# A top-p graph attention kernel: threshold formulas in the root of the probes' ratio, and the place of one pair's sums in the last selection

**Profiler page.** How to read it: one execution, slowest core, us unless ns; L and a number is a source line. 1 busy time by engine, 2 the same in 40 slices (tenths; PEclk the granted TensorE clock), 3 DMA queues, 4 the chain that set the end, 5 groups by cost and what they waited for, 6 DMA issues and landing times.

```text
span 1902.1 us, 36660 instructions
## 1 busy us (share of the span) xinstructions
PE 1559.0 (82%) x11874; PEld 1378.6 (72%) x11874; DVE 1606.9 (84%) x3665; ACT 1326.8 (70%) x1288; POOL 1229.8 (65%) x2194
## 2 busy tenths in 40 slices
PE   5749888888588888898599888898888888889864
PEld 2448877877477787788568777787777777778764
DVE  6489888888889888886747998999999999899977
ACT  5858778777487777777257777777777777678823
POOL 2477776677457677666006777777777777777753
PEclk8879999999799999998799999999999999999987
DMA  2322222222122222222001422322222222222221
GB/s 63 89 72 88 84 76 77 81 82 84 56 71 77 81 80 84 87 88 67 21 1 35 148 83 75 90 82 72 81 83 84 84 84 82 70 90 85 80 68 45
DMA packets 158447, 144.02 MB, mean 76 GB/s; under 512 B 16752, under 2 KB 157168, under 8 KB 158192
## 3 DMA queue, kind: packets, MB, share of 16 engines
q1 hardware_dynamic: 158192, 141.17, 25.1%
HBM read 139.00 MB, written 2.10 MB: 74 GB/s over the span
## 4 chain that ended last, share of the span: by engine, by line
POOLq 34%; issue 26%; DVE 21%; PE 8%; DVEq 8%; POOL 2%; SPq 0%; DMA 0%; ACT 0%; ACTq 0%
POOLq L206 32%; DVE cand L597 8%; DVE win L594 7%; DVEq L665 3%; PE lg L934 2%; PE sacc L953 2%; PE lg L935 2%; DVE cand L624 2%; DVEq L642 2%; DVE top L613 1%; DVEq L598 1%; PE aux L975 1%; DVEq L614 1%; DVE e L766 1%; POOLq L252 1%
## 5 line engine op out<-in xcount | busy, mean ns | idle before, releaser
L420 ACT ACTIVATE junk<-e,stats 128x4096 uint8<-128x4096 f32 x128 | 474.9, 3710 | 120.6 <-POOL stats L251 72.0
L446 ACT ACTIVATE pt<-aux 128x512 f32<-128x512 f32 x512 | 283.7, 595 | 293.8 <-PE aux L975 269.5
L975 PE MATMUL aux<-ident,e 128*128 128x128 f32 x2048 | 326.3, 288 | 173.2 <-ACT pt L446 137.3
L975 PEld LDWEIGHTS aux<-ident,e 128*128 128x128 f32 x2048 | 251.3, 148 | 206.0 <-issue 97.1
L573 DVE TENSOR_SCALAR_CACHE_REDUCE e<-lg 128x1024 f32<-128x1024 f32 x256 | 309.0, 1224 | 67.4 <-PE lg L935 60.4
L597 DVE MAX8 cand<-win 128x8 f32<-128x256 f32 x1040 | 352.7, 411 | 10.0 <-issue 0.4
L594 DVE SCALAR_TENSOR_TENSOR win<-e,stats 128x2048 f32<-128x2048 f32 x128 | 301.5, 2355 | 64.7 <-POOL stats L329 56.3
L953 PE MATMUL sacc<-hE,s_ring 128*128 128x129 f32 x2048 | 295.1, 284 | 37.0 <-DVE xf L756 32.5
L953 PEld LDWEIGHTS sacc<-hE,s_ring 128*128 128x128 f32 x2048 | 271.4, 199 | 49.3 <-DVE xf L756 32.7
L989 PE MATMUL pv<-hE,pt 128*128 128x129 f32 x2048 | 283.7, 284 | 20.0 <-ACT xaE L490 20.0
L766 DVE SCALAR_TENSOR_TENSOR e<-e,sm 128x4096 f32<-128x4096 f32 x65 | 291.6, 4486 | 3.4 <-issue 0.8
(11 more groups left out here) (178 smaller groups left out, 1987.1 us busy)
## 6 DMA issues: line engine op xcount, KB each, us to landing
s_ring<-in_adj_t SPq DMA_DIRECT2D x1024, 128.0 KB, 2.1
e<-in_x SPq DMA_DIRECT2D x4, 512.0 KB, 6.2
out<-e SPq DMA_DIRECT2D x8, 256.0 KB, 2.3
win<-in_u_t SPq DMA_DIRECT2D x4, 64.0 KB, 1.9
ident<-in_ident SPq DMA_DIRECT2D x1, 64.0 KB, 5.8
w<-in_w_tt SPq DMA_DIRECT2D x1, 64.0 KB, 3.7
k_hi<-in_gain SPq DMA_DIRECT2D x1, 64.0 KB, 9.2
k_hi<-in_shift SPq DMA_DIRECT2D x1, 64.0 KB, 5.3
```

Of the source, the lines that this page charges most:

```text
L420: a_(junk[:], ring(s, t)[:], ACT.Sign, bias=m[f"t{n}"][:, v:v + 1], scale=-1.0, accum_out=m[f"g{n}"][:, v:v + 1]).then_inc((g0_ready, g1_r ...
L446: a_(pt[idx % NPT][:], aux[i % 2][:], ACT.Copy).then_inc(tiles_copied, 1)
L975: last = tr(aux[q % 2][:, P * m:P * (m + 1)], buf[:, P * t:P * (t + 1)], ident[:])
```

**Timings so far.**

- time, median of 3 runs: 1903.39 us (1903.31 to 1904.09)
- profiled execution: its own time, its span: 1903.88 us, 1902.1 us
- granted TensorE clock, mean share of full speed: 0.934
- busy: TensorE matmul, VectorE, ScalarE, GpSimd: 1559.0, 1606.9, 1326.8, 1229.8 us
- the same as share of the span: 82%, 84%, 70%, 65%
- masks of whole tiles (`e<-e,sm`), of 64 tiles: 65, 4486 ns each

**Task.**

```
h = relu(layernorm(x));  R = (adj + I) / row sums;  Xf = Xa = h;  Z = 0     # N = 4096 rows, D = 128
for n in range(2):
    q, k = Xa @ W1.T @ W2.T, Xa @ W3.T
    probs = softmax(q @ k.T)                                              # N x N
    keep, in each row, the largest probs until their sum reaches 0.9
    A = kept probs / their sum
    Xf = R @ Xf;  Xa = A @ Xa
    Z = Z + Xf @ U1[n].T + Xa @ U2[n].T
out = x + layernorm(h + Z) * gain + shift
```

**Patch.** In GpSimd's formulas the ratio of the two thresholds is kept as its square root (`root`) and the inverse of that (`iroot`); 2/t0 (`it0`) and the product of slope and t0 (`rise`) are computed after the first threshold (`rise` in step 1 after the second). Gap and rise are half, and the step half, of what they were, which the constants make up for. In exact arithmetic `hi` is the same. In the last pair of each step, the sums of the pair before are read after the first half of the second tile's window, where they were read after the last pair's selection.

```diff
@@ -94,8 +94,8 @@
 
 
 
-        STATS = ("negm", "over", "z", "f", "g0", "g1", "hi", "d", "t0", "t1", "sig", "slope", "bend", "l0", "rd", "mid", "gap",
-                 "sq", "rise", "rt", "rest", "step", "a", "b", "c")
+        STATS = ("negm", "over", "z", "f", "g0", "g1", "hi", "d", "t0", "t1", "sig", "slope", "bend", "l0", "rd", "it0", "gap",
+                 "sq", "rise", "root", "iroot", "rest", "step", "a", "b", "c")
         stats = [sb(f"stats{k}", [P, 2 * len(STATS)]) for k in range(3)]
         stat = [{n: stats[k][:, 2 * i:2 * i + 2] for i, n in enumerate(STATS)} for k in range(3)]
 
@@ -255,16 +255,20 @@
 
                 m = pair_stats(pr)
                 op(ts(m["d"], m["z"], TAIL, None, ALU.mult))
-                op(ts(m["slope"], m["sig"], -SLOPE[s][0] * ZROOT, None, ALU.mult))
+                op(ts(m["slope"], m["sig"], -0.5 * SLOPE[s][0] * ZROOT, None, ALU.mult))
                 if SLOPE[s][1]:
-                    op(ts(m["bend"], m["sig"], -2.0 * SLOPE[s][1] * ZROOT, None, ALU.mult))
+                    op(ts(m["bend"], m["sig"], -SLOPE[s][1] * ZROOT, None, ALU.mult))
+                else:
+                    op(tt(m["rise"], m["slope"], m["t0"], ALU.mult))
                 op(tt(m["rd"], m["d"], NEG1.broadcast_to([P, 2]), ALU.pow))
+                op(ts(m["it0"], m["t0"], 0.5, None, ALU.mult))
+                op(tt(m["it0"], m["it0"], NEG1.broadcast_to([P, 2]), ALU.pow))
 
             def second_threshold(s, pr, v):
 
                 t = 2 * pr + v
                 m = tile_stats(pr, v)
-                t0, t1, a, b, c, l0, slope = (m[n] for n in ("t0", "t1", "a", "b", "c", "l0", "slope"))
+                t0, t1, a, b, l0, slope, root = (m[n] for n in ("t0", "t1", "a", "b", "l0", "slope", "root"))
                 pool.wait_ge(g0_ready, s * T + t + 1)
                 op(ts(a, m["g0"], N + 1e-3, t0, ALU.add, ALU.mult))
                 if SLOPE[s][1]:
@@ -276,33 +280,31 @@
                     op(ts(slope, b, l0, slope, ALU.mult, ALU.add))
                 op(ts(a, l0, m["rd"], 1e-6, ALU.mult, ALU.max))
                 op(tt(a, a, slope, ALU.pow))
-                op(ts(a, a, 0.25, 4.0, ALU.max, ALU.min))
-                ts(t1, a, t0, None, ALU.mult).then_inc(t1_ready, 1)
+                op(ts(root, a, 0.5, 2.0, ALU.max, ALU.min))
+                ts(t1, root, t0, root, ALU.mult, ALU.mult).then_inc(t1_ready, 1)
                 pool.drain()
 
             def after_second(s, pr):
 
                 m = pair_stats(pr)
-                t0, t1, a, b, l0, mid, gap, sq, rise = (m[n] for n in ("t0", "t1", "a", "b", "l0", "mid", "gap", "sq",
-                                                                       "rise"))
-                neg1, half = NEG1.broadcast_to([P, 2]), HALF.broadcast_to([P, 2])
+                a, b, l0, gap, sq, rise, root, iroot, rest = (m[n] for n in ("a", "b", "l0", "gap", "sq", "rise", "root",
+                                                                             "iroot", "rest"))
+                neg1 = NEG1.broadcast_to([P, 2])
+                if SLOPE[s][1]:
+                    op(tt(rise, m["slope"], m["t0"], ALU.mult))
                 op(ts(a, l0, 1e-9, None, ALU.max))
                 op(tt(a, a, neg1, ALU.pow))
-                op(tt(a, a, t0, ALU.mult))
-                op(tt(a, a, m["slope"], ALU.mult))
-                op(ts(a, a, -2.0 * WEIGHT, 4.0 * WEIGHT, ALU.mult, ALU.min))
+                op(tt(a, a, rise, ALU.mult))
+                op(ts(a, a, -2.0 * WEIGHT, 2.0 * WEIGHT, ALU.mult, ALU.min))
                 op(ts(rise, a, 2.0 * WEIGHT, None, ALU.mult))
                 op(tt(a, a, a, ALU.mult))
-                op(tt(b, t0, t1, ALU.mult))
-                op(tt(b, b, half, ALU.pow))
-                op(ts(mid, b, 0.5, None, ALU.mult))
-                op(tt(b, mid, neg1, ALU.pow))
-                op(tt(gap, t1, t0, ALU.subtract))
-                op(tt(gap, gap, b, ALU.mult))
+                op(tt(iroot, root, neg1, ALU.pow))
+                op(tt(gap, root, iroot, ALU.subtract))
                 op(tt(b, gap, gap, ALU.mult))
                 op(tt(sq, a, b, ALU.add))
-                op(tt(m["rt"], t1, neg1, ALU.pow))
-                op(tt(m["rest"], m["d"], l0, ALU.subtract))
+                op(tt(rest, m["d"], l0, ALU.subtract))
+                op(tt(rest, rest, m["it0"], ALU.mult))
+                op(tt(rest, rest, iroot, ALU.mult))
 
             def window_top(s, pr):
 
@@ -314,11 +316,10 @@
                 op(tt(b, b, m["rise"], ALU.add))
                 op(tt(b, b, NEG1.broadcast_to([P, 2]), ALU.pow))
                 op(tt(step, b, m["sq"], ALU.mult))
-                op(tt(a, a, m["mid"], ALU.mult))
                 op(tt(a, m["rest"], a, ALU.subtract))
-                op(tt(a, a, m["rt"], ALU.mult))
+                op(tt(a, a, m["iroot"], ALU.mult))
                 op(ts(b, a, 0.0, 2.0 * SPREAD, ALU.max, ALU.mult))
-                op(ts(a, a, 1.0 - SPREAD, SHIFT, ALU.mult, ALU.add))
+                op(ts(a, a, 1.0 - SPREAD, 2.0 * SHIFT, ALU.mult, ALU.add))
                 op(tt(a, a, b, ALU.add))
                 op(tt(a, a, step, ALU.mult))
                 op(ts(a, a, 0.75, -0.5, ALU.min, ALU.max))
@@ -586,10 +587,10 @@
             OK = flags[0][:, 0:2]
             DONE, LOB, HIB, PAR, Q, B1, B2, B3 = (sm[:, 16 + i:17 + i] for i in range(8))
 
-            def window(s, pr, v, hi):
+            def window(s, pr, v, hi, parts=range(NWC)):
 
                 buf = ring(s, 2 * pr + v)
-                for c in range(NWC):
+                for c in parts:
                     cols = slice(WC * c, WC * (c + 1))
                     op(v_.scalar_tensor_tensor(win[:], buf[:, cols], hi[:, v:v + 1], buf[:, cols], ALU.is_lt,
                                                ALU.mult, accum_out=lh[:, NWC * v + c:NWC * v + c + 1]))
@@ -670,7 +671,7 @@
                 m = stat[pr % 3]
                 c = slice(v, v + 1)
                 v_.tensor_copy(HI[:, c], m["hi"][:, c])
-                v_.tensor_tensor(Q, m["step"][:, c], m["t1"][:, c], ALU.mult)
+                v_.scalar_tensor_tensor(Q, m["step"][:, c], 2.0, m["t1"][:, c], ALU.mult, ALU.mult)
                 v_.tensor_copy(DONE, OK[:, c])
                 v_.tensor_scalar(LOB, m["d"][:, c], 0.5 / N, None, ALU.mult)
                 v_.memset(HIB, 2.5)
@@ -784,7 +785,7 @@
                     for j in range(CHUNKS, PROJ):
                         projected(j)
                     dve.drain()
-                if p >= 2:
+                if 2 <= p < PAIRS:
                     attended(s, p - 2)
                 if rx_units(p - 1):
                     scaled(s, rx_units(p - 1)[-1])
@@ -797,9 +798,12 @@
                             scaled(s, units[0])
                         settled(s, p, (0, 1))
                     else:
-                        for v in range(2):
-                            window(s, p, v, stat[p % 3]["hi"])
-                            settled(s, p, (v,))
+                        window(s, p, 0, stat[p % 3]["hi"])
+                        settled(s, p, (0,))
+                        window(s, p, 1, stat[p % 3]["hi"], (0,))
+                        attended(s, p - 1)
+                        window(s, p, 1, stat[p % 3]["hi"], (1,))
+                        settled(s, p, (1,))
 
             quarter = [dve.alloc_register(f"quarter{q}") for q in range(4)]
             for buf in flags:
```

**Outcome.** New time over old: 0.9672, so faster.

The changed kernel takes 1840.77 us (median of 4 runs, 1839.43 to 1844.45). The kernel before took 1903.72 us in the same comparison, and the ratio is 0.9672 (95% interval 0.9656 to 0.9689). So it is 3.3% or 63 us faster, where 16 us were forecast.

What follows compares the result with a forecast made beforehand. VectorE, busy for 84% of the span, was taken to bound most of the kernel. Gains of 8 us (first and last pairs), 2 us (other waits) and 6 us (earlier sums) made 16 us, so 1887.5 us, range 1880 to 1896.

Steps and rivals of the forecast that it cites:

- That GpSimd can pay only in VectorE's waits for its bound: Whole kernel: a GpSimd change pays only where VectorE's window waits for GpSimd's threshold, 16 times, 56.3 us in all.
- That a wait of 1.8 us on average caps the gain: Waits other than at first and last pairs: 1.8 us on average, gain partly turning into another wait, 2 us in all.
- The price of the operations: GpSimd behind the second threshold: 2.7 us less a pair in step 0, 2.4 us in step 1; 8 us counted.
- The operations added ahead of the second threshold: GpSimd ahead of the second threshold: two or three operations with one power, 1.2 to 1.6 us, mostly while ScalarE counts.
- Sums taken earlier at the end of step 0: Last pair of step 0: TensorE starts its products earlier, five of 16 units done before the second mask; 6 us gained.
- Nothing at the end of step 1: End of step 1: ScalarE's queue stops behind the final normalization after four copies, TensorE regains nearly nothing; 0 us.
- The strongest way to the other side: Added operations ahead of the second threshold delay GpSimd, held up by VectorE, 0.6 us in 32 pairs: 1908 us; slower 0.04.

**Why the time fell by 63 us and not by 16.**

**The main cause.** In eleven of the 16 pairs of step 0 (the inner pairs) the kernel before ran in a closed loop, longer than VectorE's own work: a bound from GpSimd, GpSimd's next first threshold, ScalarE's counting passes, the second threshold, GpSimd's formulas, the next bound. GpSimd went from each bound straight on (0.2 us) to the next first threshold; after the change it waits 0.5 to 0.9 us there for ScalarE's exponentials, so the loop is open. Two of GpSimd's small operations in it lay under VectorE's two masks, so the loop closed over VectorE as well: from a pair's first window to the end of its second mask are 36.4 us in both kernels, from there to the next window about 16 us before and 12 us after. A pair took 52.2 to 52.5 us, with VectorE busy for 45.1 us. The formulas behind the second threshold got 2.7 us shorter, and the pair now takes 48.3 us, with VectorE busy for 45.0 us; eleven such pairs, at 4 us each, make 45 of the 48 us that step 0 saved. With the formulas alone changed the kernel took 1841.0 us against 1840.8 for the whole change, and with five unused operations (2.7 us) added to them it was back at the time before (ratio 1.0007, 0.9992 to 1.0022), with inner pairs of 51.7 to 52.8 us. Step 0 gave back 43 of its 48 us then; that the totals agree to 1 us is in part chance, as step 1 became 6.8 us longer than before and the passage between the steps stayed 8.7 us shorter.

**That GpSimd can pay only in VectorE's waits for its bound.** This is the step that failed. The prediction read one row, 56.3 us in 16 waits, and priced all but the first and last pairs at 2 us in all; the eleven inner pairs alone gained 45 us. The waits for the bound fell by 23.0 us (56.3 to 33.3), those of VectorE for logits by 31.2 us (60.4 to 29.2). The loop's slack showed in several rows, each of them small in a pair: VectorE waited 1.6 us for the bound and, in the same pair, 3.0 us for logits, which were late because ScalarE's copies stood in its queue behind a count that waited 4.2 us for GpSimd's second threshold. ScalarE's waits for GpSimd's thresholds came to 72.0 and 47.4 us, and fell to 18.1 and 3.2 us. Those rows were in the trace, and a wait for the bound of 1.1 to 1.7 us that comes back in every inner pair (3.4 at the last) says that the bound is late each time anew.

**That a wait of 1.8 us on average caps the gain.** A pair gained 4.0 us from 2.7 us of operations. Once the bound is posted ahead of the window, the next first threshold starts earlier against VectorE's window (0.7 us, in two timelines of step 0) and that of the first tile is out 3.4 us earlier, since only one of its operations and not two falls under a window; ScalarE starts its counts 2.4 us earlier, and the second threshold is out 0.6 us before VectorE's two masks start. Before, the masks (4.49 us each) fell on it and stretched two of its operations of 0.56 and 0.23 us to 4.57 and 4.08 us. With 1.0 us of unused operations added to the changed kernel, nine inner pairs had the held threshold and took 50.1 to 50.6 us, two did not and took 48.3 and 48.7 us: the held threshold costs 2.0 us a pair. The other 2.0 us are GpSimd's formulas behind the masks. With a wait that puts the masks of the kernel before behind the threshold, ScalarE's wait was gone and the kernel was slower all the same (ratio 1.0036, inner pairs of 52.8 to 53.1 us): the masks held two operations of the formulas in place of the threshold's, and the bound was as late as ever. So the loop has to be shorter for the freed threshold to pay.

**The price of the operations**, 2.7 us less a pair in step 0, was right: VectorE's wait ahead of the first window fell from 27.6 to 24.8 us, and that ahead of the last pair of step 1 from 6.8 to 4.7 us. (The start of the first window, 2.8 us earlier, is no proof by itself: with the old formulas it lay between 92.8 and 95.8 us.) At the last pair of step 0 the wait did not fall (3.4 before, 3.8 after), though the pair was 5.5 us shorter. The operations added ahead of the second threshold hid behind ScalarE's passes in step 0, as said: with them in place and the old length behind the threshold step 0 took 800.0 us, no more than the 804.9 us before.

**Sums taken earlier at the end of step 0**, priced at 6 us: right. With only that moved, the passage between the steps fell from 137.9 to 131.8 us and the kernel took 0.9964 (0.9946 to 0.9983) of its time. As forecast, TensorE did five units and then stood until the second mask.

**Nothing at the end of step 1**, priced at 0: a small miss. That end took 78.7 us before, 81.1 after, 81.6 with the sums alone moved, and 78.9 with the formulas alone, so the move costs it. The inserted reads lie between VectorE's two half windows, and TensorE stood still for 15.5 us after three units before ScalarE's copies let it go on. How the 2.4 us divide between these two was not tried. On top of the new formulas the move of the sums changes nothing that can be told from the times (1841.0 and 1840.8 us): it takes 6.6 us off the passage, and step 1 (3.3 us) and the end (2.2 us) are longer by nearly as much. Why step 1 is, no run shows.

**The strongest way to the other side**, operations ahead of the second threshold running into VectorE's masks, was the right place with the wrong sign: that collision was already there in the kernel before, and the change took it away.

What stays open: why the kernel before with 1.0 us of unused operations got 32 us slower, where its profiled execution, the fastest of four, was 21 us above that of the kernel before; and why some pairs of step 1 take 53 us and others 51, in all these kernels.

**What to carry to other kernels.**

Where the same short wait comes back in every round of a pipeline, measure the period and write down the loop that closes it, over all engines; the slack of that loop may be spread over several engines' waits, and a single one of them, as here the 1.6 us for the bound, does not bound what a shorter link can bring. Ask what the shorter link lets another engine do before the next long exclusive operation starts, for such a collision makes the period jump and not slide: 1.0 us of operations more in the changed kernel gave pairs of 48.3 or 50.3 us, and little between. Removing a collision alone is no cure while the loop stays long.

**What the runs showed of the hardware.**

A mask on VectorE (128 x 4096, two inputs from SBUF, 4.49 us) stretched the GpSimd operation beside it to 3.7 to 4.9 us in the pairs shown, even where that has two elements a row and takes 0.20 us alone; two masks in a row held two GpSimd operations, 8.2 to 9.4 us in all. VectorE's windows (128 x 2048, two inputs from SBUF, 2.35 us) did the same: the first operation of a first threshold took 2.37 us beside one and 0.29 us without. GpSimd's power on 128 x 2 took 0.71 us, a product 0.20 us, and 0.14 to 0.18 us lay between the end of one and the start of the next, where the program drains. The granted TensorE clock rose with the denser step 0 (0.92 to 0.96), but two neighbouring pairs of the kernel before with 0.97 and 0.93 took 52.4 and 52.5 us, and with 1.0 us of unused operations in the changed kernel neighbouring pairs of 48.3 and 50.3 us both had 1.00, so the clock is not what the pairs gained.
